# The last sum of each stage, the next norm's mean and the final store by channel halves, with fewer dummy matmuls there

## What was changed

The last sum into the residual is made half by half. TensorE signals after the matmuls of half 0 (`half_sum`) and again after those of half 1; VectorE scales and adds half 0, signals (`half_added`), then half 1. The norm's mean runs with the half as its outer loop, and waits for each half by itself. The token stage's copy and the last attention's sum signal by halves too; a2's signal stays one. The dummies at the end of f0 are 4 where there were 11, at the end of f1 and f2 2 where there were 4. The store of the output is two transfers, one for each half.

```diff
+        class Halves:
+            stages = ("a0", "f0", "a1", "f1", "f2", "f3")
+            def summed(self):
+                return sem("half_sum"), self.n
+            def added(self):
+                return sem("half_added"), self.n
...
             def pe(self, pe):
-                pe.wait_ge(*self.ready)
-                for i, c in self.parts:
-                    for k in range(C):
+                for k in range(C):
+                    pe.wait_ge(*self.ready[k])
+                    for i, c in self.parts:
                         mm = pe.matmul(ps[:, i, 0:c.stop - c.start], mean_mat, self.src[:, k, c], start=(k == 0), stop=(k == C - 1))
-                    mm.then_inc(sem("ln_mean"), 1)
+                        if k == C - 1:
+                            mm.then_inc(sem("ln_mean"), 1)
...
-            dve.wait_ge(sem("tok_ps"), 1)
-            dve.tensor_copy(HT[:, :, 1:N], ps[:, 2:4, 0:D]).then_inc(sem("tok_h"), 1)
+            for d in range(C):
+                dve.wait_ge(sem("tok_ps"), d + 1)
+                dve.tensor_copy(HT[:, d, 1:N], ps[:, 2 + d, 0:D]).then_inc(sem("tok_h"), 1)
...
             def add(n):
+                if n == HP - 1:
+                    dve.wait_ge(*Halves("a0").summed())
+                    dve.tensor_tensor(HT[:, 0, 0:N], HT[:, 0, 0:N], ps[:, 3, 0:N], ALU.add).then_inc(Halves("a0").added()[0], 1)
+                    dve.wait_ge(sem("pair_y"), HP)
+                    dve.tensor_tensor(HT[:, 1, 0:N], HT[:, 1, 0:N], ps[:, 6, 0:N], ALU.add).then_inc(sem("pair_added"), 1)
+                    return
...
-                keep_clock(pe, 4, bank=0)
+                keep_clock(pe, 2, bank=0)
...
+                    if final and d == 0:
+                        mm.then_inc(Halves(self.p).summed()[0], 1)
...
+                dve.wait_ge(*Halves(self.p).summed())
+                dve.tensor_tensor(HT[:, 0, :], HT[:, 0, :], ps[:, 4, 0:w], ALU.add).then_inc(Halves(self.p).added()[0], 1)
                 self.wait(dve, "out", f.units)
-                dve.tensor_tensor(HT[:, :, :], HT[:, :, :], ps[:, 4:6, 0:w], ALU.add).then_inc(self.sem("added"), 1)
+                dve.tensor_tensor(HT[:, 1, :], HT[:, 1, :], ps[:, 5, 0:w], ALU.add).then_inc(self.sem("added"), 1)
...
-                    keep_clock(pe, 11, bank=0)
+                    keep_clock(pe, 4, bank=0)
...
+                def last_scale():
+                    u = f.units - 1
+                    b, k = self.out_bank(u), self.weight_row(dve, u)
+                    self.wait(dve, "added", u - 1)
+                    for d in range(C):
+                        if d == 0:
+                            dve.wait_ge(*Halves(self.p).summed())
+                        else:
+                            self.wait(dve, "out", u + 1)
+                        o, x = self.scaled[u % 2][:, d, :], ps[:, b + d, 0:w]
+                        if self.p == "f3":
+                            ins = dve.scalar_tensor_tensor(o, x, vec("f3_b2")[:, u * C + d:u * C + d + 1], k, ALU.add, ALU.mult)
+                        else:
+                            ins = dve.tensor_tensor(o, x, k, ALU.mult)
+                        ins.then_inc(self.sem("taken"), 1)
+                        self.wait(dve, "taken", u + 1 + d)
                         self.wait(dve, "added", u)
+                        dve.tensor_tensor(self.h[:, d, 0:w], self.h[:, d, 0:w], o, ALU.add)\
+                            .then_inc(Halves(self.p).added()[0] if d == 0 else self.sem("added"), 1)
...
-            sp.wait_ge(*f3.done())
-            sp.dma_start(out.rearrange("(c p) t -> p c t", p=P), HO[:, :, :]).then_inc(sem("stored"), 16)
-            sp.wait_ge(sem("stored"), 16)
+            for d in range(C):
+                sp.wait_ge(*f3.halves()[d])
+                sp.dma_start(out[d * P:(d + 1) * P, :], HO[:, d, :]).then_inc(sem("stored"), 16)
+            sp.wait_ge(sem("stored"), 16 * C)
```

More of the change, by code:

```diff
@@ L189, in keep_clock, with __init__ @@
                 pe.matmul(ps[:, bank, 0:P], x, x, start=True, stop=True)
+        class Halves:
+            stages = ("a0", "f0", "a1", "f1", "f2", "f3")
+            def __init__(self, stage):
+                self.n = Halves.stages.index(stage) + 1
+            def summed(self):
+                return sem("half_sum"), self.n
+            def added(self):
+                return sem("half_added"), self.n
         class Norm:
@@ L313, in tok_pe @@
                     mm = pe.matmul(ps[:, 2 + d, 0:D], wtok[0:r, k, d * P:(d + 1) * P], xt[0:r, k, :], start=(k == 0), stop=(k == 2))
-            mm.then_inc(sem("tok_ps"), 1)
+                mm.then_inc(sem("tok_ps"), 1)
         def cls_column(dve):
@@ L327, in tok_dve @@
             dve.memset(ps[:, 4:6, 0:SCW], 0.0).then_inc(sem("pair_added"), 1)
-            dve.wait_ge(sem("tok_ps"), 1)
-            dve.tensor_copy(HT[:, :, 1:N], ps[:, 2:4, 0:D]).then_inc(sem("tok_h"), 1)
+            for d in range(C):
+                dve.wait_ge(sem("tok_ps"), d + 1)
+                dve.tensor_copy(HT[:, d, 1:N], ps[:, 2 + d, 0:D]).then_inc(sem("tok_h"), 1)
             dve.wait_ge(sem("vecs_in"), 16)
             decay_dve(dve)
-        tok_norm = Norm(HT, HT, (sem("tok_h"), 3), gamma=vec("tok_gamma"))
+        tok_norm = Norm(HT, HT, [(sem("tok_h"), 3), (sem("tok_h"), 4)], gamma=vec("tok_gamma"))
         def tok_cls(dve):
@@ L337, in tok_cls @@
             cls_column(dve).then_inc(sem("h0"), 1)
-        n0 = Norm(HT, XN, (sem("h0"), 1), scale=1.0 + EPS, eps=1, gamma=vec("ln_gamma"))
+        n0 = Norm(HT, XN, [(sem("h0"), 1)] * C, scale=1.0 + EPS, eps=1, gamma=vec("ln_gamma"))
         ar = Arena(floor)
@@ L452, in output @@
                     mm = pe.matmul(ps[:, 3 + 3 * d, 0:N], raw("a0", n)[:, 1024 + d * P:1024 + (d + 1) * P], og0, start=True, stop=True)
+                    if n == HP - 1 and d == 0:
+                        mm.then_inc(Halves("a0").summed()[0], 1)
                 mm.then_inc(sem("pair_y"), 1)
@@ L642, in a0_pool @@
                     .then_inc(sem("a0_prepg"), 1)
-        h_a0 = (sem("pair_added"), HP + 1)
+        h_a0 = [Halves("a0").added(), (sem("pair_added"), HP + 1)]
         class Layer:
@@ L681, in total @@
                         "hps": every, "sig": every, "raw": every * f.gated, "raws": f.units * f.gated,
-                        "hi": (f.units if f.gated else every) * split, "hid": (f.units if f.gated else every) * split, "out": f.units, "taken": f.units * plain,
+                        "hi": (f.units if f.gated else every) * split, "hid": (f.units if f.gated else every) * split, "out": f.units, "taken": (f.units + 1) * plain,
                         "added": f.units if plain else 1, "logits": 1, "cw": 1, "cwps": 1, "cwt": 1, "rows_out": 16,
@@ L696, in done, with halves @@
                 return self.at("added", self.total("added"))
+            def halves(self):
+                return [Halves(self.p).added(), self.done()]
             def src(self, kind, u):
@@ L1148, in outputs @@
                                 mm = pe.matmul(out, raw("f3_dn", u)[:, col:col + P], self.hid[u % 2][0][:, m, :], start=first, stop=last)
+                        if u == f.units - 1 and d == 0:
+                            mm.then_inc(Halves(self.p).summed()[0], 1)
                     mm.then_inc(self.sem("out"), 1)
@@ L1206, in scale @@
                     ins.then_inc(self.sem("taken"), 1)
-                    if u == f.units - 1:
-                        self.wait(dve, "taken", u + 1)
+                def last_scale():
[14 more added lines that the diff above has]
+                        self.wait(dve, "taken", u + 1 + d)
                         self.wait(dve, "added", u)
-                        dve.tensor_tensor(self.h[:, :, 0:w], self.h[:, :, 0:w], o, ALU.add).then_inc(self.sem("added"), 1)
+                        dve.tensor_tensor(self.h[:, d, 0:w], self.h[:, d, 0:w], o, ALU.add)\
+                            .then_inc(Halves(self.p).added()[0] if d == 0 else self.sem("added"), 1)
                 for u in range(f.units):
@@ L1247, in dve @@
                 scale(f.units - 2)
-                scale(f.units - 1)
+                last_scale()
             def pool(self, pool):
@@ L1257, in build @@
         f0 = Plain(FFNS[0], HT, h_a0)
-        n1 = Norm(HT, XN2, f0.done(), scale=1.0 + RMS_EPS, eps=2, hi=xs[0])
+        n1 = Norm(HT, XN2, f0.halves(), scale=1.0 + RMS_EPS, eps=2, hi=xs[0])
         ar = Arena(attn)
@@ L1326, in output @@
                     mm = pe.matmul(ps[:, 3 + 3 * d, 0:N], raw("a1", n)[:, 768 + d * P:768 + (d + 1) * P], og1, start=True, stop=True)
+                    if n == HP - 1 and d == 0:
+                        mm.then_inc(Halves("a1").summed()[0], 1)
                 mm.then_inc(sem("pair_y"), 1)
@@ L1426, in add @@
             def add(n):
+                if n == HP - 1:
+                    dve.wait_ge(*Halves("a1").summed())
```

(17 more changed lines are left out.)

## What the kernel has to compute

```python
h = tok(x)                                  # rows projected, normed, cls token put in front
for attn, ffn in layers:                    # four different pairs
    h = h + attn(layernorm(h))
    h = h + ffn(layernorm(h))
# layernorm: xc = h - mean(h over channels); xc * rsqrt(mean(xc * xc) + eps)
```

## Where the time went without the edit

| | |
|---|---|
| time, median of 3 (lowest to highest) | 626.63 us (626.41 to 626.7) |
| span of the profiled execution, its slowest core (core 0) | 624.8 us |
| spans of the eight cores | 620.3 to 624.8 us |
| mean granted TensorE clock, core 0; cores 2 and 4 | 0.993; 1.000 |
| granted clock of core 0, 70.0 to 76.0 us; from 76 us on | 0.50; full |
| TensorE busy, share of the span | 94% |
| VectorE busy, ScalarE busy | 65%, 50% |
| chain that ended last: TensorE, VectorE, "issue", ScalarE | 81%, 7%, 6%, 5% |

### Profiler output for the unedited kernel

How to read it: one execution, slowest core, us unless ns; L and a number is a source line. 1 busy time by engine, 2 the same in 40 slices (tenths; PEclk the granted TensorE clock), 3 DMA queues, 4 the chain that set the end, 5 groups by cost and what they waited for, 6 DMA issues and landing times.

```text
span 624.8 us, 15785 instructions; the slowest of 8 cores (620.3 to 624.8 us)
## 1 busy us (share of the span) xinstructions
PE 589.4 (94%) x5323; PEld 547.4 (88%) x5323; DVE 407.8 (65%) x1010; ACT 309.8 (50%) x745; POOL 97.6 (16%) x119
## 2 busy tenths in 40 slices
PE   7799898999999999889999999999999889989997
PEld 6799887999999988789998864799998879979996
DVE  1677566988786467669988364489977477950101
ACT  2822225663654155547766235377664647804331
POOL 0122210026345000000000100000100065630100
PEclk9999799999999999999999999999999999999999
DMA  8823333295423035533853031028943100210960
GB/s 230 278 69 137 137 136 136 75 340 210 175 78 116 2 102 173 199 136 141 331 222 135 15 123 69 1 73 272 344 191 120 67 1 2 69 68 26 330 220 10
DMA packets 14283, 86.83 MB, mean 139 GB/s; under 512 B 1596, under 2 KB 2302, under 8 KB 6014
## 3 DMA queue, kind: packets, MB, share of 16 engines
q1 hardware_dynamic: 14206, 85.83, 39.8%
HBM read 85.62 MB, written 0.20 MB: 137 GB/s over the span
## 4 chain that ended last, share of the span: by engine, by line
PE 81%; DVE 7%; issue 6%; ACT 5%; POOL 1%; DVEq 0%; ACTq 0%; POOLq 0%
PE ps L275 37%; PE ps L752 5%; PE ps L1148 5%; PE ps L1839 4%; PE ps L189 4%; PE ps L413 3%; PE ps L1853 2%; PE ps L452 1%; PE ps L1504 1%; PE ps L1326 1%; PE ps L1302 1%; PE ps L391 1%; PE ps L1292 1%; PE ps L1559 1%; PE ps L282 1%
## 5 line engine op out<-in xcount | busy, mean ns | idle before, releaser
L189 PE MATMUL ps<-mean_sb 128*128 128x128 f32 x382 | 53.4, 283 | 4.0 <-DVE HT L1429 1.6
L189 PEld LDWEIGHTS ps<-mean_sb 128*128 128x128 f32 x382 | 48.3, 197 | 7.3 <-issue 7.1
L1255 POOL TENSOR_TENSOR HT<-HT,f0scaled 128x516 f32<-128x516 f32 x8 | 35.1, 4387 | 82.8 <-DVE f0scaled L1205 82.8
L2007 DVE TENSOR_TENSOR_SCAN hb<-dA,h,ps 128x256 f32<-128x256 f32 x64 | 42.4, 725 | 7.6 <-ACT dA L1929 4.7
L1171 ACT ACTIVATE f0raw<-ps 128x516 f32<-128x516 f32 x36 | 21.9, 609 | 37.7 <-PE ps L275 36.3
L1176 ACT ACTIVATE f3hid<-ps,vecs 128x130 f32<-128x130 f32 x64 | 20.1, 366 | 32.9 <-PE ps L752 32.9
L1839 PE MATMUL ps<-dg,dt 128*128 128x256 f32 x128 | 33.3, 384 | 2.4 <-DVE hb L2007 0.8
L1203 DVE SCALAR_TENSOR_TENSOR f3scaled<-ps,vecs,f3rows 128x130 f32<-128x130 f32 x16 | 4.9, 348 | 43.9 <-PE ps L1148 36.7
L225 ACT ACTIVATE SQ<-XC 128x258 f32<-128x258 f32 (+1 forms) x17 | 7.1, 420 | 49.1 <-DVE XC L248 48.9
L752 PE MATMUL ps<-XN,ring 128*128 128x130 f32 x256 | 30.0, 275 | 0.3 <-DVE XN L240 0.3
L1148 PE MATMUL ps<-f3hid,ring 128*128 128x130 f32 x256 | 30.0, 274 | 0.0
(11 more groups left out here) (767 smaller groups left out, 2070.4 us busy)
## 6 DMA issues: line engine op xcount, KB each, us to landing
ring<-in_w_f_up SPq DMA_DIRECT2D x33, 1024.0 KB, 6.1
ring<-in_w_f_dn SPq DMA_DIRECT2D x25, 1024.0 KB, 8.0
ring<-in_w_a SPq DMA_DIRECT2D x8, 706.0 KB, 17.3
ring<-in_w_a SPq DMA_DIRECT2D x8, 577.5 KB, 4.3
f2rowsb<-f_rows SPq DMA_DIRECT2D x1, 2193.0 KB, 19.9
f2rowsa<-f_rows SPq DMA_DIRECT2D x1, 1548.0 KB, 12.1
f1rowsb<-f_rows SPq DMA_DIRECT2D x1, 1032.0 KB, 10.5
ring<-in_w_a SPq DMA_DIRECT2D x1, 1024.0 KB, 14.8
```

Source lines behind the costliest of these rows:

```text
L189: pe.matmul(ps[:, bank, 0:P], x, x, start=True, stop=True)
L1255: pool.tensor_tensor(self.h[:, :, 0:w], self.h[:, :, 0:w], self.scaled[u % 2], ALU.add).then_inc(self.sem("added"), 1)
L2007: ins = dve.tensor_tensor_scan(hb3[q % HB][:, i, :], dA3[q % DA][:, i, :], state_in(q)[:, i, :], h03[:, ct, n:n + 1], ALU.mult, ALU.add)
```

## Expected

TensorE was taken to bound the stages, a short serial chain the seams. Gains of 0.6 + 0.45 + 0.5 + 0.8 + 0.25 + 0.3 + 0.6 = 3.5 us gave 623.1 us, range 621.4 to 625.6.

## Measured

Faster: a run takes 0.58% less time than it did.

The changed kernel takes 622.76 us (median of 4 runs, 622.12 to 623.86) where the kernel before takes 626.52 us (median of 4, 626.21 to 626.7). The ratio is 0.9942, with a 95% interval from 0.993 to 0.9954: 3.76 us, or 0.6%, less.

A forecast was written before the change was run, and what follows sets the result against it.

The forecast's parts named there:

- a0 and a1: Ends of a0 and a1: one half's add and half of the first part's mean leave the chain; 0.6 and 0.45 us.
- f0: End of f0: scale and add shrink from 0.70 to 0.4 us each, VectorE's weight split sets the end; 0.5 us gained.
- the fewer dummies add nothing to it: End of f0: dummies end past the add, but VectorE's 1.29 us weight split sets the end, so cutting them gains nothing.
- f1 and f2's ends: Ends of f1 and f2: the 0.69 us add halves, fewer dummies and half 0's mean fill the same time; 0.4 us each.
- The last attention: Seam at the last attention: shortening by halves gives 0.25 us.
- The token stage: Token stage: shortening by halves gives 0.3 us.
- The end: Kernel's end: one scale of two (0.61 us) and part of the add leave, second store carries half the bytes; 0.6 us.
- The way to slower, a falling clock: Around f0's seam: TensorE idles about a microsecond more, clock falls to 0.50, two dips cost 6 us: 629 us; slower 0.06.

## Review

### Why the prediction was right, and where it missed

A stage is an attention block (a0 to a3) or a mixture of experts (f0 to f3); a seam is the stretch from the start of a stage's last output matmul to the start of the next norm's centring; dummies are matmuls into a spare bank that TensorE runs meanwhile.

The main cause of the 3.76 us is the one forecast: at each seam between stages only a short serial chain runs, and by halves a part of that chain moves under the matmuls that still write the other half. Over all eight cores' traces the seams from a0 to f3 became 2.64 us shorter (0.54 + 0.40 + 0.45 + 0.50 + 0.40 + 0.57, less 0.22 after a2) and the end 1.33 us, while f1 took 0.36 us more. Cores that held full clock throughout spanned 616.85 us in the median where it had been 620.5, so the clock is not the cause. The work of the engines stayed (TensorE busy 588.7 us after 589.4). The forecast was 623.1 us, measured were 622.76. That it came so close is in part luck: the terms of the forecast that were too small by 1.15 us together (the end, the last attention, f1 and f2) stand against 0.99 us of terms that were too large or not seen.

- **a0 and a1: 0.6 and 0.45 us forecast, 0.54 and 0.45 found.** Right, in mechanism and size: one add of a half (0.37 us) and half of the first part's mean leave the chain. With the changed kernel's mean summed by token parts again, 0.21 and 0.12 us came back.

- **f0: 0.5 us forecast, 0.40 found, by two terms that were not seen.** The scale and the add fell from 0.70 to 0.43 us each, as forecast. VectorE's weight split still ends just where the centring begins, also as forecast. Unseen was that the new code makes the waits for the routing row and for the sum before it ahead of the wait for the output, so two steps of 0.07 us in VectorE's queue leave the chain: where VectorE's pause, told next, is absent, the scale starts 0.38 us after the last output matmul, before 0.52. Unseen, too, was that VectorE makes a pause of some 0.35 us at certain counts of its instructions, and that one falls on this scale: with the pause moved away by 36 tiny instructions this seam took 2.53 us, a gain of 0.76.

- **The step that failed: that at f0's end "the fewer dummies add nothing to it", as VectorE sets the end there.** It was argued from the kernel before, where it is nearly true: with the new numbers of dummies and nothing else that seam fell by 0.08 us and the time ratio was 1.0001 (0.999 to 1.0012). In the changed kernel the old 11 dummies lengthened it by 0.62 us, to 3.51, more than before the change: half 1 was in the residual at 207.93 us, and the mean could start only at 208.73, behind the dummies. Once the chain on VectorE is shorter the dummies are the longer branch. At f1 and f2 the forecast did count on the cut, as it had the fewer dummies and half 0's mean fill the time of the old dummies. There the old 4 dummies lengthened the seams by 0.43 and 0.33 us, nearly the whole gain. Over the three seams the cut is worth 1.38 us of the change, and only with the halves. The forecast had both together, so its sum held; its sentence on the cause at f0 did not. The times agree in direction, 624.03 us against 622.76, but their intervals overlap; it is the seams, the same on all eight cores, that show it.

- **f1 and f2's ends: 0.8 us forecast, 0.90 found.** Right, with the cut of the dummies as its condition. Of the 0.90, 0.36 came back with the mean by token parts.

- **The last attention: 0.25 us forecast, 0.57 found.** The half-wise mean gives 0.22, as the seam grew from 1.39 to 1.61 us when the mean alone was put back to token parts. The other 0.35 is one VectorE pause that stood before the centring in the kernel before, and that the change's added instructions moved elsewhere. From the start of the mean's matmuls to the centring there were 1.14 us before and there are 0.79 now:

```profile
557.10 0.68 PE L212 MATMUL ps<-HO,mean_sb 128*128 128x130 f32 x4 [0.54 <-DVE HO L2052]
558.24 0.43 DVE L248 TENSOR_TENSOR XC<-HO,ps 128x260 f32<-128x260 f32 x1 [1.22 <-PE ps L212]
```

```profile
556.45 0.69 PE L225 MATMUL ps<-HO,mean_sb 128*128 128x130 f32 x4 [0.32 <-DVE HO L2109]
557.24 0.42 DVE L262 TENSOR_TENSOR XC<-HO,ps 128x260 f32<-128x260 f32 x1 [0.65 <-PE ps L225]
```

- **f1's inside: no change forecast, +0.36 us found.** The same pause, now in front of f1's first product. With 36 more tiny instructions in an idle place f1 went from 80.01 back to 79.68 us. In the kernel before such a pause stood near the end of f2, with 0.63 us of idle VectorE where the changed kernel has 0.24:

```profile
479.48 0.43 DVE L1042 TENSOR_TENSOR f2hid1lo<-f2prod,f2hid1hi 128x258 fp32r<-128x258 f32 x1 [0.63 <-ACT f2hid1hi L1024]
```

f2's last 25.7 us became 0.18 us shorter on all eight cores, a gain that the sum of the seams does not contain.

- **a2's end: no change forecast, +0.22 us found.** The new order of the mean is used there too, though both halves come with one signal; then part 0 is centred after six matmul instructions in place of four. From the second mean instruction to the centring there were 0.60 us before and 0.83 with the change; with the old order put back there were 0.60 again.

- **The token stage: 0.3 us forecast, 0.05 kept.** From the last token matmul the first centring came 0.28 us sooner (2.13 for 2.41 us), but a0's centring only 0.05 us (7.69 for 7.74). a0's norm, too, waits for one signal and sums the mean in the new order, which there costs the same 0.23 us (0.61 to 0.83 from the second mean instruction to the centring, 0.60 with the old order put back).

- **The end: 0.6 us forecast, 1.33 found, the term most mis-sized.** VectorE's part fell by 0.39 us (1.21 to 0.82). The two waits made early give 0.14. The rest is the store: 2.88 us from its issue to the end before, 2.09 after. With one store in the changed kernel it was 2.61, so the smaller second transfer is worth 0.52 us, where the forecast had about 0.2 (its 0.6 less VectorE's 0.4); the remaining 0.27 is within the spread of that transfer between cores (2.55 to 3.69 us in the kernel before).

- **The way to slower, a falling clock, did not come.** It wanted TensorE idle for about a microsecond more around f0's seam; TensorE idled 0.29 us there, ahead of half 1's mean. Granted clock 0.50 shows in stretches of 3.4 or 6.8 us near 31, 70, 259, 494 and 557 us from the start, on some cores and not on others, never at a seam whose dummies were cut. In the profiled executions with the old dummies four and six of the eight cores had one before their last microseconds (the kernel before, and the changed kernel with its old dummies restored); in the six with the fewer dummies it was two to seven. Over all cores the mean granted clock was 0.9955 in 21 executions of the kernel before and 0.9968 in four of the changed one.

### What to carry to other kernels

Where stages meet in a serial chain, cut the last output, its sum and the next reduction along the reduction's own axis, and signal each piece: what the last piece does not need can then hide, where the engines are free for it. Look then for what had been harmless beside the longer chain (filler matmuls, waits that could be made earlier), as it may be the longer branch now, and test it in the new kernel, not in the old one. Do not use the piecewise order where all pieces come with one signal (it cost 0.23 us at each of two norms here), and do not read a shift of 0.4 us at an untouched place as an effect of the idea before the instruction count has been varied.

### What the runs showed of the hardware

VectorE pauses in front of certain instructions, the same on all eight cores: 0.40 to 0.43 us pass between the end of a semaphore wait and the instruction, where 0.04 to 0.05 is usual. Counted in the trace's records of VectorE from 0, waits included, the pauses with more than 0.2 us of idle time are at 1723 and 1979 in the kernel before, 187, 699 and 955 in the changed one (and in the runs with the old dummies, one store, or the mean by parts), 187, 1083, 1339 and 1851 with 18 more instructions, and 1467 with 36 more. All of them leave the remainder 59 when divided by 128. That only a 128th record carries one is what these traces show; that every 128th does is inferred, since most are hidden. ScalarE shows no such pause; GpSimd shows one in every profiled kernel, at its record 192, with 0.38 to 0.40 us where 0.09 is usual.

The Trainium skill, "Runtime: NRT & Kernel Launch", section "Instruction fetch mechanics", says that an engine's instruction memory is refilled in blocks of 16 KiB, 256 instructions, and that crossing a block is mostly hidden. That would make such a pause a matter of count, as the two runs with added instructions show it; the distances here are multiples of 128, some of them odd multiples (1083 - 187 = 7 x 128), so in this trace's count the measurement decides for 128, and where VectorE was idle the crossing was not hidden. The page of the changed kernel's profile has two queues of instruction transfers:

```profile
q8 instruction: 45, 0.74, 0.5%
q14 instruction: 32, 0.26, 0.2%
```

On the second a packet has 0.26 MB / 32, about 8.2 KB, half of the block that the Trainium skill gives and so, by its 256 instructions a block, about 128 instructions (an estimate). In the changed kernel such a packet starts 0.62 to 0.94 us after the start of each of the three paused instructions in 23 of 24 readings over the eight cores; at other pauses (187 and 1083 with 18 more instructions, 1467 with 36 more, 1979 in the kernel before) the next one starts 1.4 to 6.1 us after. This points to instruction fetch; no run varied it, so it is not shown.

The second thing is the store: from the last issue to the end of the span there were 2.09 us with a transfer of one half and 2.61 with one of both halves in the otherwise unchanged kernel (medians of eight cores). Over all profiled kernels it was 2.09 to 2.22 us with a half, and 2.56 to 2.88 with both.
